# Graph attention, rebuilt pipeline: the v bias moves into the copy of v, the residual to VectorE, and the projections are spread over both graphs of a pair

### What does this kernel compute?

```python
# x (64, 128, 384), adj (64, 128, 128), H = 12 heads, HD = 32, all float32
q, k, v = (split_heads(x @ W + b) for W, b in ((Wq, bq), (Wk, bk), (Wv, bv)))
scores = einsum('bhqd,bhkd->bhqk', q, k) / sqrt(HD) + beta * adj[:, None]
scores = where(adj[:, None] > 0, scores, -9e15)
out = einsum('bhqk,bhkd->bhqd', softmax(scores), v)
return layernorm(x + merge_heads(out))
```

### Which lines change?

- v: `bv_row` is added in VectorE's copy of v out of PSUM. GpSimd no longer makes `x_bv`.
- The residual is added by VectorE from `x_nat`; GpSimd keeps `rstd` alone.
- The scores of a graph are one run of 24 matmuls, at the start of the slot; before they were two runs with a projection between them.
- The attention goes round four row groups of `ps_attT` in each chunk, and starts when both halves of `probsT` are there; before it went round two, half by half.
- Each slot projects three q or k units and one v unit of the next pair (before: two v and two q units in one slot, four units in the other).
- VectorE's order is new: logits, both maxima, normalize, reciprocal, half of the x split or of the mask, scaling, `probsT`, residual, the other half of the split or mask, statistics, copy of v. The layer norm comes one slot earlier, and the pipeline ends one slot pair earlier.
- Two loads of the prologue change places, and the second x split comes before the first mask.

```diff
-                    if not isinstance(p, int) or p >= 2:
-                        sp.wait_ge(xbv_ready, p - 1)
+                    if graph_exists(p, 0, 4):
+                        sp.wait_ge(y_ready, 2 * p - 2)
...
-            sp.dma_start(ident[:], identity).then_inc(ident_loaded, 16)
-            sp.dma_start(bv_row[:], bv.to_broadcast([P, D])).then_inc(bv_loaded, 16)
             load_xT(1, 1)
             load_adj(0, 0)
+            sp.dma_start(bv_row[:], bv.to_broadcast([P, D])).then_inc(bv_loaded, 16)
+            sp.dma_start(ident[:], identity).then_inc(ident_loaded, 16)
...
-            def scores(p, par, s, chunks):
-
...
+            PASSES = ((w_hi, xT_hi), (w_lo, xT_hi), (w_hi, xT_lo))
+
+            def scores(p, par, s):
+                if graph_exists(p, s, 2):
+                    pe.wait_ge(probsT_a, 2 * p + s - 1)
+                    pe.wait_ge(probsT_b, 2 * p + s - 1)
+                elif graph_exists(p, s, 1):
+                    pe.wait_ge(logits_ready, 2 * p + s)
+                for c in range(C):
                     if s == 0:
                         pe.wait_ge(qk_copied, 6 * p + 4 + c)
                     for j in range(J):
                         rows = slice(HD * j, HD * j + HD)
                         mm = pe.matmul(ps_score[:, j, c * N:(c + 1) * N], qT[par][rows, c, s * N:(s + 1) * N],
                                        kT[par][rows, c, s * N:(s + 1) * N], start=True, stop=True)
-                if chunks[-1] == C - 1:
-                    mm.then_inc(scores_done, 1)
...
                 pe.wait_ge(probsT_a, 2 * p + s)
+                pe.wait_ge(probsT_b, 2 * p + s)
+                pe.wait_ge(v_copied, 2 * p + s)
                 if graph_exists(p, s, 2):
                     pe.wait_ge(attT_copied, 2 * p + s - 1)
-                if s:
-                    pe.wait_ge(v_copied, 2 * p + 2)
                 v_of = v[par] if s else v[1 - par]
-                for half in range(2):
-                    if half == 1:
-                        pe.wait_ge(probsT_b, 2 * p + s)
-                    for c, j in ((c, half * J // 2 + j) for c in range(C) for j in range(J // 2)):
+                for c in range(C):
+                    for j in range(J):
                         h = J * c + j
                         mm = pe.matmul(ps_attT[HD * j:HD * j + HD, c * N:(c + 1) * N],
                                        v_of[:, 1 - s, h * HD:(h + 1) * HD], probsT[1 - s][:, j, c, :],
                                        start=True, stop=True)
                 mm.then_inc(attT_done, 1)
...
+            def project_qk(r, par, u, bank, first):
+
+                m = u % C
...
+                    if first:
+                        pe.wait_ge(w_ready, C * (u // C) + c + 1)
+                    for w_half, x_half in PASSES:
+                        mm = pe.matmul(ps_proj[:, bank, 0:W2], w_half[:, u // C, c, m * P:(m + 1) * P],
+                                       x_half[par][:, c, :], start=(n == 0), stop=(n == 3 * C - 1))
...
+            def project_v(par, s, first):
+                n = 0
...
+                        mm = pe.matmul(ps_proj[:, s if first else 1, 0:D], x_half[par][:, c, s * N:(s + 1) * N],
+                                       w_half[:, 2, c, :], start=(n == 0), stop=(n == 3 * C - 1))
+                        n += 1
+                mm.then_inc(v_done, 1)
...
+                if not pair_exists(p + 1):
+                    return
+                before = 6 * p + 6 + 3 * s
+                if n == 0:
+                    if s == 0:
+                        pe.wait_ge(xT_ready, p + 2)
+                        if isinstance(p, int) and p == 0:
+                            pe.wait_ge(v_copied, 1)
+                    pe.wait_ge(qk_copied, before)
+                    project_qk(p + 1, 1 - par, 3 * s, 0, False)
+                elif n == 1:
+                    pe.wait_ge(v_copied, 2 * p + 2 + s)
+                    project_qk(p + 1, 1 - par, 3 * s + 1, 1, False)
+                elif n == 2:
+                    pe.wait_ge(qk_copied, before + 1)
+                    project_qk(p + 1, 1 - par, 3 * s + 2, 0, False)
+                else:
+                    pe.wait_ge(qk_copied, before + 2)
+                    project_v(1 - par, s, False)
 
             def slot(p, par, s):
-
                 if graph_exists(p, s, 0):
-                    scores(p, par, s, (0,))
+                    scores(p, par, s)
+                if isinstance(p, int) and p == 0 and s == 0:
+                    for g in range(2):
+                        pe.wait_ge(qk_copied, 5 + g)
+                        project_v(0, g, True)
                 unit(p, par, s, 0)
-                if graph_exists(p, s, 0):
-                    scores(p, par, s, (1, 2))
-                if graph_exists(p, s, 2):
-                    turn_back(p, par, s)
+                if graph_exists(p, s, 2):
+                    turn_back(p, s)
                 unit(p, par, s, 1)
-                unit(p, par, s, 2)
                 if graph_exists(p, s, 1):
                     turn_probs(p, s)
+                unit(p, par, s, 2)
                 unit(p, par, s, 3)
                 if graph_exists(p, s, 1):
                     attend(p, par, s)
 
+            pe.wait_ge(xT_ready, 1)
             for u in range(6):
-                project(0, 0, u)
+                if u >= 2:
+                    pe.wait_ge(qk_copied, u - 1)
+                project_qk(0, 0, u, u % 2, True)
             pe.wait_ge(ident_loaded, 16)
...
             def slot(p, par, s):
-                units = ((2, 3, 4, 5) if s else (None, None, 0, 1)) if pair_exists(p + 1) else (None,) * 4
-
-                def copy_unit(n):
-                    if units[n] is not None:
-                        copy_qk(p + 1, 1 - par, units[n])
-
+                if graph_exists(p, s, 2):
+                    copy_attT(p, s)
                 if graph_exists(p, s, 1):
-                    exps(p, par, s, 1, 5, 8)
-                copy_unit(0)
+                    exps(p, par, s, 1, 6, 9)
+                copy_unit(p, par, s, 0)
                 if graph_exists(p, s, 1):
-                    exps(p, par, s, 1, 8, H)
-                copy_unit(1)
-                copy_unit(2)
+                    exps(p, par, s, 1, 9, H)
+                copy_unit(p, par, s, 1)
                 if graph_exists(p, s, 1):
                     copy_probsT(p, s)
                 if graph_exists(p, s, 0):
-                    exps(p, par, s, 0, 0, 2)
-                copy_unit(3)
+                    exps(p, par, s, 0, 0, 3)
+                copy_unit(p, par, s, 2)
                 if graph_exists(p, s, 0):
-                    exps(p, par, s, 0, 2, 3)
-                if graph_exists(p, s, 1):
-                    copy_attT(p, s)
-                if graph_exists(p, s, 0):
-                    exps(p, par, s, 0, 3, 5)
+                    exps(p, par, s, 0, 3, 6)
 
...
-            def copy_v(p, par, g):
...
-                    dve.wait_ge(attT_done, 2 * p - 2)
-                dve.tensor_copy(v[par][:, g, :], ps_proj[:, g, 0:D]).then_inc(v_copied, 1)
-
...
+            def copy_v(r, par, s, bank):
+
+                dve.wait_ge(v_done, 2 * r + s + 1)
+                dve.tensor_tensor(v[par][:, s, :], ps_proj[:, bank, 0:D], bv_row[:], ALU.add).then_inc(v_copied, 1)
+
...
+            def residual(p, par, s, quad):
+                n = 2 * p + s - 1
+                if s == 0:
+                    dve.wait_ge(x_loaded[1 - par], 16 * (quad + par))
+                dve.wait_ge(att_scaled, n)
+                dve.tensor_tensor(y[s][:], attended[:], x_nat[1 - par][:, s, :], ALU.add).then_inc(y_ready, 1)
...
             def slot(p, par, s, quad):
-                if graph_exists(p, s, 3):
-                    scale_attended(p, par, s)
-                if graph_exists(p, s, 4):
-                    stored = quad - 1 if not isinstance(p, int) or p >= 4 else None
-                    normalize(p, par, s, stored)
-                if s == 0 and pair_exists(p):
-                    copy_v(p, par, 0)
-                if s == 1 and pair_exists(p + 2):
-                    split_x(p + 2, par, quad + 2)
                 if graph_exists(p, s, 0):
                     make_logits(p, par, s)
+                    make_max(p, s, 0)
+                    make_max(p, s, 1)
+                if isinstance(p, int) and p == 0 and s == 0:
+                    dve.wait_ge(bv_loaded, 16)
+                    for g in range(2):
+                        copy_v(0, 0, g, g)
                 if graph_exists(p, s, 3):
+                    stored = quad + par - 1 if not isinstance(p, int) or p >= 3 else None
+                    normalize(p, par, s, stored)
+                if graph_exists(p, s, 2):
+                    invert(p, par, s)
+                if s == 0 and pair_exists(p + 2):
+                    split_x_hi(p + 2, par, quad + 2)
+                if s == 1 and pair_exists(p + 1):
```

(194 more changed lines are left out.)

29 lines of the change are left out of this document (8 added, 21 removed).

### What does the profiler show before the change?

The page is one execution under the profiler, slowest core; times in us unless marked ns, Lnnn a source line. Parts: engine busy times, 40 slices in busy tenths (PEclk is TensorE's granted clock), DMA queues, the critical chain, the costliest instruction groups (busy, mean ns, idle before and its releaser), DMA issues.

```text
span 634.2 us, 18239 instructions
## 1 busy us (share of the span) xinstructions
PE 583.5 (92%) x6336; PEld 525.1 (83%) x6336; DVE 549.5 (87%) x809; ACT 467.8 (74%) x1868; POOL 176.7 (28%) x233
## 2 busy tenths in 40 slices
PE   5899999999999999999999999999999999999983
PEld 5788888889888889888889888889888889888962
DVE  4878898998898998898998898998898998898884
ACT  4587778777778777778777778777778777778772
POOL 1103233133233133233133233133233133233233
PEclk9999999999999999999999999999999999999985
DMA  7300222210222210222210222210222220211101
GB/s 245 117 18 18 84 84 83 83 62 21 83 83 83 83 58 24 83 83 83 83 59 23 83 83 83 83 59 24 83 83 83 83 63 20 83 58 51 52 26 50
DMA packets 32415, 44.18 MB, mean 70 GB/s; under 512 B 2320, under 2 KB 28304, under 8 KB 32400
## 3 DMA queue, kind: packets, MB, share of 16 engines
q1 hardware_dynamic: 32304, 43.98, 21.7%
q0 software_dynamic: 96, 0.00, 0.0%
HBM read 31.40 MB, written 12.58 MB: 69 GB/s over the span
## 4 chain that ended last, share of the span: by engine, by line
PE 51%; DVE 31%; issue 13%; ACT 2%; DMA 1%; DVEq 1%; SPq 0%; POOL 0%; POOLq 0%
PE ps_proj L293 17%; PE ps_proj L290 11%; PE ps_score L251 8%; DVE logits L469 8%; DVE neg_max L476 8%; PE ps_attT L269 6%; PE ps_score L229 6%; DVE xT_hi L446 6%; DVE probsT L485 3%; PE ps_att L240 3%; DVE normed L518 2%; DVE mask_pos L455 1%; DVE inv_sum L498 1%; ACT probs L350 1%; DMA w_raw<-in_wk 1%
## 5 line engine op out<-in xcount | busy, mean ns | idle before, releaser
L350 ACT ACTIVATE probs<-logits,neg_max 128x128 f32<-128x128 f32 x768 | 298.9, 393 | 0.1
L290 PE MATMUL ps_proj<-xT_hi,w_hi 128*128 128x256 f32 x576 | 173.6, 301 | 6.5 <-DVE w_lo L438 5.8
L290 PE MATMUL ps_proj<-xT_hi,w_lo 128*128 128x256 f32 x576 | 162.6, 282 | 0.0
L290 PE MATMUL ps_proj<-xT_lo,w_hi 128*128 128x256 f32 x576 | 162.5, 282 | 0.0
L350 ACT ACTIVATION_READ_ACCUMULATOR probs<-logits,neg_max 128x1 f32 x768 | 146.7, 191 | 0.0
L251 PE MATMUL ps_score<-ident,probs 128*128 128x128 f32 x768 | 97.4, 277 | 33.0 <-DVE logits L469 30.6
L469 DVE TENSOR_TENSOR logits<-ps_score,mask 128x1536 f32<-128x1536 f32 x64 | 112.3, 1754 | 8.3 <-PE ps_score L229 7.8
L476 DVE TENSOR_REDUCE neg_max<-logits 128x6 f32<-128x768 f32 x128 | 119.0, 931 | 0.0
L290 PEld LDWEIGHTS ps_proj<-xT_hi,w_hi 128*128 128x128 f32 x576 | 109.2, 190 | 10.8 <-DVE xT_lo L448 5.7
L251 PEld LDWEIGHTS ps_score<-ident,probs 128*128 128x128 f32 x768 | 84.7, 141 | 39.7 <-issue 34.2
L595 POOL TENSOR_TENSOR var_eps<-mean_var,eps 128x1 f32<-128x1 f32 x64 | 12.1, 190 | 354.0 <-DVE mean_var L544 354.0
(11 more groups left out here) (36 smaller groups left out, 763.6 us busy)
## 6 DMA issues: line engine op xcount, KB each, us to landing
xT_raw<-in_xT SPq DMA_DIRECT2D x32, 384.0 KB, 3.7
x_nat<-in_x SPq DMA_DIRECT2D x32, 384.0 KB, 3.4
out<-normed SPq DMA_DIRECT2D x32, 384.0 KB, 2.7
adj_raw<-in_adj SPq DMA_DIRECT2D x32, 128.0 KB, 3.2
w_raw<-in_wq SPq DMA_DIRECT2D x3, 192.0 KB, 3.7
w_raw<-in_wk SPq DMA_DIRECT2D x3, 192.0 KB, 6.3
w_raw<-in_wv SPq DMA_DIRECT2D x3, 192.0 KB, 6.4
bv_row<-in_bv SPq DMA_DIRECT2D x1, 192.0 KB, 5.6
```

Source lines behind the costliest of these rows:

```text
L290: mm = pe.matmul(ps_proj[:, u % 2, 0:W2], w_half[:, u // C, c, m * P:(m + 1) * P], x_half[par][:, c, :], start=(n == 0), stop=(n == 3 * C ...
L350: e = act.activation(probs[t][:, j, c, :], logits[t][:, j, c, :], ACT.Exp, bias=neg_max[t][:, i:i + 1], accum_out=row_sum[(2 * par + s - b ...
```

### How long did it take before?

| what | value |
|---|---|
| busy us (share): PE | 583.5 (92%) |
| DVE | 549.5 (87%) |
| ACT | 467.8 (74%) |
| POOL | 176.7 (28%) |
| DVE instruction, mean ns: logits / half of the maxima / half of probsT | 1754 / 931 / 958 |
| normed / attended / stats / copy of v | 912 / 558 / 551 / 550 |
| xT_hi / xT_lo (once a pair) | 1260 / 980 |
| mask_neg / mask_pos / mask (once a pair) | 287 / 339 / 426 |
| reciprocal / mean_var | 219 / 172 |
| PE transposes of probs waiting for DVE logits | 30.6 us, 30 times |
| chain that ended last | PE 51%, DVE 31%, issue 13% |
| chain: nine q or k passes of one unit / nine v passes | 1.07 us / 1.59 us |
| chain: twelve transposes of probs / three turn-backs | 1.53 us / 0.48 us |

### What was expected?

PE and VectorE were taken to share the steady-state bound: a first slot of 9.4 us on VectorE and a second of 8.7 us on PE make 18.1 us a pair, 0.9 less, some 29 us in all: 607 us, range 594 to 624.

### What happened to the run time?

Change in run time: -11.0%.

The kernel after takes 566.47 us (median of 4 runs, 565.82 to 566.96), the kernel before 636.06 us. The ratio is 0.8905, with a 95% interval of 0.8892 to 0.8918: 69.6 us less, where 29 were forecast. The profiled execution after spans 564.9 us.

The account below looks back on a forecast made before the run.

Parts of the forecast that it names:

- residual hardly matters to VectorE: On VectorE, the added residual, estimated at 0.49 us, and normalize, falling by 0.44, would leave its sum hardly moved.
- the wait for logits: PE's idle waits for logits, 30.6 us, one in each pair, would end because the x split now stands elsewhere.
- Normalize: On VectorE, normalize, 0.912 us in the mean and 1.35 beside GpSimd's bias add, would fall by 0.44 us.
- VectorE's slot with the x split: The pair's first slot, held by VectorE: 9.8 us by the means, 9.2 after overlap, 9.4 with a little for waits.
- the 0.2 for waits: A little for waits in the first slot, taking VectorE's 9.2 us to 9.4 us.
- the overlap: On VectorE, about 6% off the means: slots of 9.8 and 8.6 us become 9.2 and 8.1 us.
- PE was put at about 8.7 us a graph: PE's pieces per graph: scores, attention, three units, v, transposes and turning back; about 8.7 us, holding the second slot.
- The runs of 24: On PE, scores in one run of 24 about 0.96 us, 0.27 less; attention in four groups about the same, 0.14 less.
- The feared slow side: Attention waits for both halves of probsT, VectorE's coming late; without overlap 19.4 us a pair, 648 us; slower 0.09.
- The little off the end: At the pipeline's end, the earlier layer norm would take a little off; no size given.

### Why was the prediction right in direction and wrong in size?

- **The main cause: the orders of PE and VectorE were rebuilt so that each engine's waits fall under the other's work, and PE alone sets the time.** The chain after runs on PE without a wait in the steady state: 8.29 us a slot, 16.56 us a pair, where the pair took 19.03 us. Added one after another to the kernel before: v's bias and the residual moved from GpSimd to VectorE alone, 627.1 us; longer matmul runs alone, 627.1; both, 618.7; with VectorE's copy of the transposed probabilities behind its maxima and the x split behind that, 599.1; the whole change, 566.5. So 17.4 us belong to cheaper instructions in the old order, 19.6 us to VectorE's order, and the last 32.7 us to the rest of the change; with clocks as they were granted, each of these steps is good to some 3 us. The rest puts one unit between scores and turning back and two behind the transposes, so that attention no longer waits for its copies, and gives both slots of a pair the same projections; the layer norm comes a slot earlier. In the run of 599.1 us a pair took 17.63 us, 1.07 more than after: 0.61 us are attention waiting for VectorE's copy, twice 0.15 us turning back, which took 0.48 behind the scores and takes 0.33 behind a projection, and twice 0.07 us attention, 0.86 against 0.79 behind a projection without a break. 31 times 1.07 is 33. These pieces hang on where the units stand in a slot; what the even spread of q, k and v by itself is worth stays open, since neither it nor the new places were run alone. VectorE has little to spare: with one GpSimd add beside its cast in each pair, the cast took 1.20 us longer and the pair 0.86.
- **The parts need each other.** Longer runs of scores and attention were worth 9 us in the old pipeline, where two units stood between scores and transposes before and after; the old runs put back into the new pipeline cost 80.3 us (646.8 us). There a projection unit moved from behind the scores to between their two pieces, and what was left behind them, 1.55 us, no longer covered the 2.01 us from scores to transposes. Parts priced one by one, as the prediction did, miss this.
- **Right: the residual hardly matters to VectorE, and the wait for logits ends.** The residual was put at 0.49 us and took 0.549. Normalize was to fall to 0.47 us and has 0.472. The waits of the transposes for logits, 30.6 us, fell to 2.8. It was VectorE's order that ended them: in the run of 599.1 us, with the projections spread as before, they were down to 1.0.
- **Wrong step: VectorE's slot with the x split was put at 9.2 us, 9.4 with waits, and thus as the bound.** It was 8.36 us (from logits at 304.48 to logits at 312.84 in the trace after). The sum kept `xT_hi`, the cast in the x split, at 1.26 us, its mean of before; after, it is 0.50 us, which is 0.76 of the 1.04 us. That mean held the same delay by GpSimd that the prediction had taken out of normalize. In the timeline before it runs beside GpSimd's residual:

```profile
309.55 1.09 POOL L588 TENSOR_TENSOR y<-attended,x_bv 128x384 f32<-128x384 f32 x1 [1.76 <-DVE attended L503]
309.70 1.36 DVE L446 CAST xT_hi<-xT_raw 128x768 fp32r<-128x768 f32 x1
```

One GpSimd add beside it in the kernel after raised it to 1.69 us (1.54 in the mean) and the kernel to 592.0 us, so the delay is shown, and so is that the relief is needed in the new order: a pair went from 16.56 us to 17.42. The rest of the 1.04 us is the 0.2 for waits, which did not come in this slot, and the overlap: the means of after add up to 9.12 us, and 8.36 is 8% less, where 6% were taken off.
- What the Trainium skill states in "SBUF — State Buffer", section "Who interferes with whom", is that VectorE's copy, cast and tensor_scalar in their two-port modes and GpSimd hold one shared pair of ports in turn, the later one blocked in full until the first is through. The trace agrees: the cast that began during the add ended 0.42 us after the add did, and normalize, which came first, kept 0.47 us.
- **Wrong step: PE was put at about 8.7 us a graph; it takes 8.29.** Transposes were taken at 1.53 us and turning back at 0.48, from pieces of the old chain; they take 1.31 and 0.33. The 1.53 us belong to a run that starts after a wait (1.52 or 1.53 in the chains where it does, 1.31, in a few slots up to 1.38, where a projection runs ahead of it). The runs of 24 were high as well: attention 0.79 instead of 0.96, scores 0.88 instead of 0.96. That estimate was made from timeline lengths, which overlap their neighbours; by that measure they are 0.86 and 0.95, so 0.07 of each miss comes from mixing two measures. The other way, the unit behind the scores takes 1.26 instead of 1.07.
- **The feared slow side did not come.** The worry was that VectorE's copy of the transposed probabilities, late in its new order, would hold up the attention and make a pair 19.4 us, from slots of 10.1 and 9.3 us that no row gives (the means added up to 9.8 and 8.6). The copy ended at 310.35 (309.40 + 0.95), 0.59 us ahead of the attention at 310.94, since a q or k unit and the v unit, 1.06 + 1.59 us, run in between.
- Together: 9.4 + 8.7 = 18.1 us was forecast for a pair, 1.54 us above the 16.56 measured; 1.04 us of that is VectorE's slot, 0.41 us PE's slot, and 0.09 us stay because the two slots as measured, 8.36 on VectorE and 8.29 on PE, are not quite cut at the same places. The pair was thus missed by 1.54 us, which 32 times is 49, and the time by only 40.5, because the ends of the pipeline, taken as unchanged but for a little, came out otherwise. The old pipeline's first and last pairs were shorter than 19.03 us, so that its 31 pairs from the second logits to the last took 583.4 us and not 590; the first slot, from logits to logits, now takes 10.1 us instead of 6.3. The little off the end was right: from the last logits on 21.1 us instead of 23.4.

### What carries over to other kernels?

Where two engines hand one buffer to and fro, write down for each hand-over what work of the waiting engine stands in its program between the request and the use, and whether it is longer than the other engine's answer; an order is worth what it covers: here, putting one unit of 1.07 us in front of the end of the scores, with attention in two groups and not four, cost 80 us. Price an instruction by its undisturbed length, the short one among its rows, once the disturber is to go, for every instruction of that kind and not only for the one where it was noticed. Take the length of a piece of a chain from a place like the one where it will stand: the twelve transposes have 1.52 us behind a wait and 1.31 behind a projection.

### What did the hardware show that was not expected?

- A run of twelve transposes that starts after a wait takes 1.52 us in the chain, and 1.31 us behind a projection without a break. In the timeline the two last 1.53 and 1.48 us: most of the difference is that the unbroken run begins 0.16 us before the projection ahead of it ends (306.81 against 306.97 in the trace after), and the chain counts only what follows that end.
- The first projection unit behind the 32-row score matmuls takes 1.26 us, behind the transposes 1.06. A v unit behind the attention took 1.76 us in the run of 599.1 us, where one behind a projection takes 1.59 in the kernel after.
- The Trainium skill says in "TensorEngine Tiling (Array Packing)", section "Tiling Modes", that changing the tiling mode drains TensorE. The 0.2 us behind scores and attention agree with this; no run here separated it from other causes.
